# One expert stage: block numbers packed and read once, routed blocks written out, expert weights spread over more turns

**Trace summary.** How to read it: one execution, slowest core, us unless ns; L and a number is a source line. 1 busy time by engine, 2 the same in 40 slices (tenths; PEclk the granted TensorE clock), 3 DMA queues, 4 the chain that set the end, 5 groups by cost and what they waited for, 6 DMA issues and landing times. The chain is left out here.

```text
span 4550.2 us, 104541 instructions
## 1 busy us (share of the span) xinstructions
PE 3858.7 (85%) x34578; PEld 2964.3 (65%) x34579; DVE 3453.0 (76%) x5403; ACT 2420.2 (53%) x4087; POOL 2747.2 (60%) x2145
## 2 busy tenths in 40 slices
PE   5659999999999999999997746871499999999945
PEld 3427777777777777777776635761276766766734
DVE  4658888888888887888884364437798888888957
ACT  4625555555555554555553043331187777777833
POOL 5567777777777776777770173337355555555532
PEclk8879999999999999999998868995699999999956
DMA  6258778868878787788764486554354444444410
GB/s 248 106 124 164 162 169 178 166 143 179 166 154 175 167 160 163 163 167 174 175 144 130 132 240 158 140 130 126 116 127 122 125 119 125 125 120 123 115 33 25
DMA packets 1236100, 657.47 MB, mean 144 GB/s; under 512 B 1087825, under 2 KB 1162449, under 8 KB 1230654
## 3 DMA queue, kind: packets, MB, share of 16 engines
q1 hardware_dynamic: 1218654, 606.60, 58.1%
q0 software_dynamic: 9216, 22.03, 1.6%
q10 hardware_dynamic: 7760, 22.55, 1.4%
HBM read 187.16 MB, written 142.34 MB: 72 GB/s over the span
## 5 line engine op out<-in xcount | busy, mean ns | idle before, releaser
L2007 POOL TENSOR_TENSOR b_pTl<-b_pe,b_pTh 125x1344 f16<-125x1344 f32 x192 | 538.3, 2804 | 484.0 <-ACT b_pTh L2066 460.3
L111 PE MATMUL a_pa<-a_pTh,a_ch 125*128 125x224 f16 x3072 | 798.8, 260 | 24.8 <-issue 13.0
L113 PE MATMUL a_pa<-a_pTh,a_cl 125*128 125x224 f16 x3072 | 798.2, 260 | 0.0
L112 PE MATMUL a_pa<-a_pTl,a_ch 125*128 125x224 f16 x3072 | 797.8, 260 | 0.0
L698 ACT ACTIVATE a_pr<-a_pr,a_nmax 112x1500 f32<-112x1500 f32 x256 | 395.1, 1543 | 561.7 <-DVE a_nmax L777 561.7
L826 POOL TENSOR_TENSOR a_ksq<-a_kb 125x512 f32<-125x512 f32 x384 | 435.6, 1134 | 280.0 <-DVE a_kb L759 204.6
L843 POOL TENSOR_TENSOR a_kb<-a_kb,a_rk 125x512 f32<-125x512 f32 x384 | 511.0, 1331 | 68.5 <-POOL a_kb L843 34.3
L777 DVE CUSTOM_DVE_ANT_0 a_pr<-a_ps,a_mask 112x1500 f32<-112x1500 f32 x256 | 439.6, 1717 | 127.5 <-PE a_ps L113 127.3
L791 DVE SCALAR_TENSOR_TENSOR a_pl<-a_pr,a_inv,a_ph 112x1500 f16<-112x1500 f32 x256 | 508.4, 1986 | 12.5 <-ACT a_ph L705 11.7
L2112 DVE TENSOR_REDUCE b_mx<-b_ps 112x3 f32<-112x1500 f32 x256 | 439.2, 1716 | 97.4 <-PE b_ps L2189 96.0
L2059 ACT ACTIVATE b_pe<-b_pt 125x448 f32<-125x448 f32 x768 | 393.3, 541 | 164.5 <-PE b_pt L2211 159.1
(11 more groups left out here) (376 smaller groups left out, 10884.8 us busy)
## 6 DMA issues: line engine op xcount, KB each, us to landing
b_ks<-b_kn SPq DMA_DIRECT2D x768, 93.8 KB, 2.2
scratch_cT<-a_cT SPq DMA_DIRECT2D x64, 768.0 KB, 4.5
b_cT<-scratch_cT SPq DMA_DIRECT2D x32, 1536.0 KB
a_ctx<-ctx SPq DMA_DIRECT2D x128, 360.0 KB
scratch_xd<-q_zero ACTq DMA_DIRECT2D x4, 4736.0 KB
scratch_yd<-e_y SPq DMA_DIRECT2D x74, 256.0 KB, 2.2
scratch_oT<-a_ot SPq DMA_DIRECT2D x16, 896.0 KB, 4.4
m_oT<-scratch_oT SPq DMA_DIRECT2D x16, 896.0 KB
```

Source lines behind the costliest of these rows:

```text
L111: nc.tensor.matmul(out, a_hi, b_hi, start=start, stop=False)
L112: nc.tensor.matmul(out, a_hi, b_lo, start=False, stop=False)
L113: return nc.tensor.matmul(out, a_lo, b_hi, start=False, stop=stop)
L2007: nc.gpsimd.tensor_tensor(pTl[:, n % 2, :, 0:RP], pe_[:, n % NP], pTh[:, n % 2, :, 0:RP], ALU.subtract).then_inc(s["l_pool"], 1)
```

**Old kernel.**

| | us |
|---|---|
| median of 3 runs | 4555.95 |
| lowest and highest | 4551.31, 4557.84 |
| profiled execution, its own time | 4552.26 |
| its span, first to last instruction | 4550.2 |

**Reference program.**

```
scores = sigmoid(x @ gate_w)                  # 1792 x 32
keep the 2 best of 4 groups, then the 6 best experts; weights = their scores / sum
d = silu(xs @ w_gate[e]) * (xs @ w_up[e]) @ w_down[e]     # for the tokens of expert e
expert_out = sum over the token's 6 experts of d * weight
shared = silu(x @ sw_gate) * (x @ sw_up) @ sw_down
out = expert_out + shared
```

**Patch.** Four edits. (1) DVE packs four expert numbers into one integer, as digits to the base 32, so that `g.be` holds 19 words in place of 76 numbers; POOL makes the four factors 1, 32, 1024 and 32768 at the start of the routing phase. (2) PE reads all 19 words once, ahead of the shared turns, and takes a block's number out of its word by a division and a remainder. (3) All 74 routed blocks are written out on PE; there are no groups and no loop. On the other engines the turns up to 35 are written out, and the loop begins at 36. (4) 21 experts are converted in the shared turns, one or two a turn, and the other 11 in turns 14, 16, ..., 34. SP issues the weights of turns 14 and 16 before it waits for the scattered rows, and from then on at the head of a turn, for the turn four later, ahead of that turn's load of tokens.

```diff
+            own(nc.vector.tensor_tensor(digits[:], pY[0:1, 0:NWORD * PACK].rearrange("a (w n) -> a w n", n=PACK),
+                                        digit[:].unsqueeze(1).to_broadcast([1, NWORD, PACK]), ALU.mult)).done()
+            own(nc.vector.tensor_reduce(word[:], digits[:], AX.X, ALU.add)).done()
-            nc.vector.tensor_copy(g.be[:, LAG:LAG + NBX], pY[0:1, 0:NBX]).then_inc(s["filled"], 1)
+            nc.vector.tensor_copy(g.be[:], word[:]).then_inc(s["filled"], 1)
...
-    PER = 2
+    EARLY = 21
+    AHEAD = 4
+    LONG = NSH + 2 * (NE - EARLY)
...
             if 0 <= u < NSH:
-                return list(range(PER * u, PER * u + PER))
-            return [PER * NSH + u - NSH] if NSH <= u < NSH + LATE else []
+                return list(range(EARLY * u // NSH, EARLY * (u + 1) // NSH))
+            n = EARLY + (u - NSH) // 2
+            return [n] if u >= NSH and u % 2 == 0 and n < NE else []
...
+            for u in range(NSH, NSH + AHEAD):
+                for e in experts_at(u):
+                    weights(e)
             for n in range(XR):
                 sp.wait_ge(sent[n], 16 * TOPK * (NT // XR))
...
+                for e in experts_at(u + AHEAD):
+                    weights(e)
                 if exists(later(tile, 2), NU):
                     load_x(sp, gate, later(tile, 2))
-                for e in experts_at(u):
-                    weights(e)
...
+            _, words = nc.values_load_multi_w_load_instructions(
+                g.be[0:1, 0:NWORD], [mybir.EngineType.PE], min_val=0, max_val=NE ** PACK - 1)
...
-            def group(i, count):
-
-                _, held = nc.values_load_multi_w_load_instructions(
-                    g.be[0:1, ds(GB * i, count + LAG)], [mybir.EngineType.PE], min_val=0, max_val=NX - 1)
...
+            def expert(t):
+
+                if t not in experts:
+                    word = words[t // PACK]
+                    experts[t] = (word // NE ** (t % PACK)) % NE
+                return experts[t]
+
+            for t in range(NBX):
+                tile = (t + NSH, t % 2, (t + NSH) // 2)
+                if t < NE:
+
+                    pe.wait_ge(s["w_lo"], 4 * AT[t] + 4)
+                up(tile, expert(t))
+                if t >= LAG:
+                    down(later(tile, -LAG), expert(t - LAG))
+                elif t == LAG - 1:
+                    down_shared(NBS - 1)
```

More of the change, by code:

```diff
@@ L35 @@
 LAG = 2
+PACK = 4
+NWORD = -(-NBX // PACK)
 F = 1024
@@ L954, in mix0_phase @@
         bcol = a.sb("m_bcol", [128, 1])
+        digit = a.sb("m_digit", [1, PACK])
+        digits = a.sb("m_digits", [1, NWORD, PACK])
+        word = a.sb("m_word", [1, NWORD])
         pY = a.ps("m_pY", [128, 512])
@@ L1029, in _ @@
                                              base=n - 1, pattern=[[1, NE]], channel_multiplier=-1))
-            made(nc.gpsimd.memset(g.be[:, 0:LAG], 0))
+            for n in range(PACK):
+                made(nc.gpsimd.memset(digit[:, n:n + 1], float(NE ** n)))
             pipeline(pool, NT, [(rstd, 0), (rows, -1)])
@@ L1158, in _ @@
             own(nc.vector.tensor_scalar(g.idx[:], s8[:, :, 0:TOPK], 1.0, None, ALU.subtract))
-            dve.wait_ge(s["made"], 6)
+            dve.wait_ge(s["made"], 5 + PACK)
             own(nc.vector.tensor_scalar(past[:], pX[:, NE:2 * NE], jcol[:, 0:1], None, ALU.is_le)).done()
@@ L1232, in experts_phase @@
     AT = {e: n for n, e in enumerate(LINE)}
-    LATE = NE - PER * NSH
     SENDS = [(t, k) for t in range(NT) for k in range(TOPK)]
@@ L1272, in blocks @@
         def blocks(eng, turn, high):
-            for u in range(-high, NSH + 6):
+            for u in range(-high, LONG):
                 turn((u, u % 2, u // 2))
-            pairs = (NU - high - NSH - 6) // 2
+            pairs = (NU - high - LONG) // 2
             with eng.Fori(0, pairs) as i:
-                turn((2 * i + NSH + 6, 0, i + NSH // 2 + 3))
-                turn((2 * i + NSH + 7, 1, i + NSH // 2 + 3))
-            for u in range(NSH + 6 + 2 * pairs, NU + LAG):
+                turn((2 * i + LONG, 0, i + LONG // 2))
+                turn((2 * i + LONG + 1, 1, i + LONG // 2))
+            for u in range(LONG + 2 * pairs, NU + LAG):
                 turn((u, u % 2, u // 2))
@@ L1584, in _ @@
                     down_shared((u - LAG) // 2)
-            def group(i, count):
-                _, held = nc.values_load_multi_w_load_instructions(
-                    g.be[0:1, ds(GB * i, count + LAG)], [mybir.EngineType.PE], min_val=0, max_val=NX - 1)
[L1590 to L1610, removed]
+            experts = {}
+            def expert(t):
[12 more added lines that the diff above has]
+                    down_shared(NBS - 1)
+            for t in range(NBX - LAG, NBX):
+                u = t + NSH
+                down((u, u % 2, u // 2), expert(t))
 def q1_phase(nc, g, io):
@@ L2557, in build @@
             b = Alloc(nc, inner)
-            g.be = b.sb("be", [1, LAG + NBX], I32)
+            g.be = b.sb("be", [1, NWORD], I32)
             g.comb = b.sb("comb", [TT, NT, NE])
```

**Predicted.** PE bounds the routed blocks, POOL's scatters the shared turns. Terms -68.6 + 7.2 + 4.0 - 1.4 + 0.5 = -58.3 us give 4494.0 against the profile, 4497.7 against the median; range 4484 to 4530.

**After the run.** Change in run time: -0.96%.

Median 4510.69 us (4 runs, 4501.21 to 4517.22) against 4554.21 for the kernel before on the same chip: ratio 0.9904, 95% interval 0.9892 to 0.9917, 43.5 us saved. The forecast was 4497.7, so 13 us too low.

The account below looks back on a forecast made before the run.

Parts of the forecast that it names:

- Heads: Routed blocks on PE: group heads' issue waits, 28.4 us, and 7 x 1.68 of low clock behind them go.
- Decoding: PE's sequencer, each routed block: taking a number out of its word is hidden, 0 us; from above 21 us.
- the long load: PE's sequencer, start of the phase: 19 numbers and checks, some 7 us, hidden behind shared weights, cost 0; uncovered 7.
- packing: DVE, end of routing phase: two more small operations cost +0.5 us, ends 0.2 and 1; POOL's fills 0.
- Eleven experts beside the blocks: Routed turns: SP's five issues delay the tokens' load, 0.8 us for nine experts, 7.2 us, ends 2 and 13.
- Late tokens: Routed blocks without heads: small waits for tokens, scaled from ordinary turns, cost 4.0 us, ends 0 and 8.
- Shared turns: Turns before the routed blocks: seven fewer conversions stretch POOL's scatters less, -1.4 us, ends 0 and -3.
- Bytes in front of the tokens: Rival, DMA engines in routed turns: tokens queue behind weights, 18.9 us more, 4517; chance 0.10.
- Each of the eleven as dear as the four were: Rival, routed turns: conversions stand for weights again, 63 us in place of 7.2, 4554, no change; chance 0.07.
- Decoding at every address: Rival, PE's sequencer: number decoded again for sixteen addresses a block, 281 us, 4779, slower; chance 0.05.
- Program fetch: Rival, group heads: they were program fetch, so written-out code keeps them, 40 us back, 4538; chance 0.05.
- The clock: PE in routed blocks: clock should hold without heads, at 1.00 from block 2 on.

Follow-up runs that it names:

- two other orders: Changed kernel, SyncE reordered: tokens' load first, weight issues over two turns, 4510.74 us (0.9896); load, then store a turn later, then issues, 4502.44 us (0.9916).
- the third buffer: Changed kernel with three buffers for the blocks' tokens instead of two: 4494.00 us, ratio 0.9881; with 28 experts ahead as well, 4486.34 us, ratio 0.9857.
- 28 ahead: Changed kernel with 28 experts converted beside the shared blocks instead of 21: 4510.07 us, ratio 0.9890; with three token buffers as well, 4486.34 us, ratio 0.9857.
- the run with few bytes: Changed kernel with each late expert's five weight transfers moving 8 columns alone, same issues: 4502.93 us in one run (kernel before 4542.38).
- the kernel with the second order: Changed kernel with SyncE issuing tokens' load first, then the store three turns behind instead of two, then weight issues: 4502.44 us, ratio 0.9916.
- the kernel with small conversions: Changed kernel with the late experts' conversions on ScalarE and VectorE working on 8 columns alone: 4509.76 us in one run (kernel before 4542.38).
- the changed kernel again: Changed kernel unaltered, rerun on the chip of the three-buffer kernels: 4507.80 us, ratio 0.9911 to the kernel before.
- the loop kernel: Changed kernel with TensorE's blocks 32 to 71 as a loop of five turns of eight, all with block 0's expert: 4493.97 us, one run (before 4542.38).

**Why the prediction was right, and where it was off.**

**Heads.** Right: no wait of 2 us or more comes at the eighth blocks, an ordinary block takes 3.06 to 3.07. **Decoding, the long load, packing.** Right at 0, 0 and 0.5: 67.40 us for 22 blocks is 3.06 each with the decoding in it; the load takes 2.03 us at 2626.3 (0.6 more than the one of ten numbers of the earlier trace rows), its checks end at 2633.8, and TensorE waits until 2640.2 anyhow; three steps on VectorE instead of one add 0.46.

**Eleven experts beside the blocks.** Taken at 7.2; with four late experts instead of eleven 7.1 go. The mechanism was told: SyncE's own work over two turns exceeds TensorE's 6.13. The agreement to 0.1 is luck: by itself that work was put at 6.3, which gives 0.2 an expert (it took 6.5, and 7.1 on the average with the lengthened issues), and 0.8 was a choice between 0.2 and 1.4. The part about the order (tokens behind five issues) was not the point; two other orders gave the same time.

**Late tokens: the term that was mis-sized, 4.0 taken, 15.1 measured.** The 4.0 was scaled from "ordinary turns", many of which stand in later passes of a loop, where no program is read; the four small waits that it counted (blocks 13, 20, 30 and 36) all have a read beside their load. Writing out the last 42 blocks brought a 16 KB read in every 3.5 of them. The row was there: the issue of 2.14 us at 2823.70 that served to measure what TensorE forgives stands beside such a read. Transfers of the kernel before at 2823.6:

```profile
q8 instruction: 1, 0.02, 54.7%
```

I read it as a slow issue and asked what it cost, not what made it slow. The Trainium skill ("Runtime: NRT & Kernel Launch", Instruction fetch mechanics) says that an engine's instructions come in 16 KiB blocks over a DMA queue of their own, and that crossing a block boundary is "mostly hidden". The size agrees with the trace (9 packets, 0.15 MB); the cost does not, with two buffers: TensorE isn't short of instructions (with the third buffer it is busy throughout, beside the same reads); the tokens are what is held up. Behind block 40 the runs show the reads as the whole cause, and with 28 ahead at least 11.7 of the 15.1 are theirs. In blocks 5 to 27 of the changed kernel SyncE's queue shares in the 15.1, and how much of it was not separated.

**Shared turns.** Taken at -1.4, measured 0: the scatters' mean is 1020 ns with 21 conversions beside them, 1019 with 28. The Trainium skill's rule weighed there ("SBUF — State Buffer", Who interferes with whom) gave this 0; what stretches single scatters stays open.

**The sum.** 57.4 less 11.1 for the late tokens is the 46.3 that the stretch shows within 0.2; 4497.7 + 11.1 + 1.4 is 4510.2, and 4510.69 was measured. That is closer than the runs allow (they spread over 16 us, and the kernel before had a median of 4554.21 beside them): in what was saved it is 45.8 against 43.5.

**The signs.** The first six blocks took 24.97 us (23.90 in the second profile), over the 20 to 23 named, and the small waits did not end with turn 34: they go on to block 65.

**The rivals.** Bytes in front of the tokens: not at these sizes (0.99 busy above, and the run with few bytes). That rule of the Trainium skill ("DMA: Bandwidth & Descriptors", Queues, rings and completion order) on order within a ring is not touched by it: loads right behind five weight transfers landed 3.2 to 3.6 us after issue (3.9 and 4.2 for two with a program read beside them), an undisturbed one 3.2. Each of the eleven as dear as the four were: no, 7.1 us and not 63. Decoding at every address: no, 3.06 us a block. Program fetch: named only as another cause of the heads, and given 40 us there. The trace of the kernel before speaks against it: between 2925.8 and 3059 its queues of kind "instruction" move nothing, and the heads at 2933.05, 2963.16, 2993.43 and 3023.43 wait 3.7 to 4.0 us. It was a cost of its own, elsewhere. The clock: 1.00 from block 2 on was wrong for two blocks, 6 and 10, behind waits of 1.88 and 3.03.

**What to carry to other kernels.**

Code that is written out costs DMA time: look for the packets of kind "instruction", and give each transfer that a block waits for enough lead to land 2 us late (5.2 us after issue instead of 3.2 was the worst in the kernel with the second order). Before moving issues to an in-order queue, add up all its issues of a period against the period of the engine it feeds; reordering them helps nothing when the sum is over. And a row that is longer than its like (2.14 for 1.24) wants a cause before it is used as a measure.

**What the runs showed of the hardware.**

- A 16 KB read of the program is one packet of 0.9 to 1.9 us; a load on its way beside it can land with the last of its sixteen steps (4.8 us instead of 3.2).
- SyncE's issues lengthen beside such reads: 1.97 us instead of 0.46 at 2797.90, the read at 2797.98.
- With all transfers asked for a block earlier, DMA engines busy to 0.99 cost TensorE 0.5 us in 68.
- The length of a wait alone does not decide whether the clock falls: behind 1.92 us a block ran at the low clock in the kernel with small conversions (4.73 us) and one at the full clock in the changed kernel again (3.07); behind 2.66 one ran at the full clock in the loop kernel (3.07), behind 3.03 one at the low clock in the changed kernel (4.74).
